# Moving the low part of half 0 of the 32-wide layer from the vector engine to GpSimd

**Profiler page.** How to read it: one execution, slowest core, us unless ns; L and a number is a source line. 1 busy time by engine, 2 the same in 40 slices (tenths; PEclk the granted TensorE clock), 3 DMA queues, 4 the chain that set the end, 5 groups by cost and what they waited for, 6 DMA issues and landing times. The chain is left out here.

```text
span 3414.1 us, 44327 instructions
## 1 busy us (share of the span) xinstructions
PE 2765.8 (81%) x17128; PEld 2145.9 (63%) x17128; DVE 1928.0 (56%) x2482; ACT 1436.8 (42%) x2425; POOL 799.9 (23%) x717
## 2 busy tenths in 40 slices
PE   0599996859657499579995899779996699999658
PEld 0244443436445499478985889669985687887435
DVE  5988776635535432345445355354553588788643
ACT  1777775632123122243324333253333465665322
POOL 2988601212214121000000000000000144444310
PEclk9999998979878799789998999889998899999879
DMA  9300005569533457867776777668867544342134
GB/s 190 85 9 15 24 0 147 176 140 198 140 90 85 89 131 169 208 170 164 182 185 183 162 183 170 177 154 191 199 151 202 101 71 73 61 69 40 63 90 95
DMA packets 343282, 429.69 MB, mean 126 GB/s; under 512 B 260726, under 2 KB 302326, under 8 KB 317710
## 3 DMA queue, kind: packets, MB, share of 16 engines
q1 hardware_dynamic: 342599, 422.08, 52.2%
q0 software_dynamic: 496, 5.01, 0.4%
HBM read 254.42 MB, written 164.42 MB: 123 GB/s over the span
## 5 line engine op out<-in xcount | busy, mean ns | idle before, releaser
L1177 DVE STREAM_TRANSPOSE spec_chan<-spec_form_in 128x1024 f32<-128x1024 f32 x256 | 491.9, 1945 | 64.5 <-PE fno_pz L1396 64.5
L1487 ACT ACTIVATE fno_act<-fno_pz 128x320 f32<-128x320 f32 x512 | 224.0, 437 | 607.5 <-PE fno_pz L1396 607.5
L1372 POOL TENSOR_SCALAR fno_minus<-fno_both 96x960 f32<-96x960 f32 x32 | 103.7, 3240 | 1344.3 <-DVE fno_both L1587 1344.3
L1579 DVE COPY fno_wfreq<-fno_pw 128x240 f32<-128x240 f32 x256 | 97.6, 395 | 470.2 <-PE fno_pw L1429 468.2
L1396 PEld LDWEIGHTS fno_pz<-spec_cols,spec_chan 128*128 128x128 f32 x3072 | 348.2, 192 | 12.3 <-issue 9.5
L1396 PE MATMUL fno_pz<-spec_cols,spec_chan 128*128 128x96 f32 x3072 | 350.0, 275 | 2.0 <-ACT spec_cols L1495 2.0
L1452 PE MATMUL fno_pz<-fno_act,fno_wt 128*40 128x64 f32 x2304 | 205.9, 264 | 148.9 <-DMA fno_act<-scratch_modes 106.4
L1715 POOL TENSOR_TENSOR head_hact_lo<-head_hact,head_hact_hi 128x512 fp32r<-128x512 f32 x128 | 228.0, 1784 | 401.7 <-DVE head_hact_hi L1862 401.7
L1429 PE MATMUL fno_pw<-fno_fw,fno_act 128*128 128x96 f32 x2560 | 303.4, 277 | 14.4 <-DVE fno_wfreq L1579 8.6
L1429 PEld LDWEIGHTS fno_pw<-fno_fw,fno_act 128*128 128x128 f32 x2560 | 291.4, 192 | 26.9 <-DVE fno_wfreq L1579 14.8
L1452 PEld LDWEIGHTS fno_pz<-fno_act,fno_wt 128*40 128x40 f32 x2304 | 198.2, 139 | 158.9 <-issue 143.5
(11 more groups left out here) (195 smaller groups left out, 4977.7 us busy)
## 6 DMA issues: line engine op xcount, KB each, us to landing
scratch_form<-fno_act SPq DMA_DIRECT2D x32, 2560.0 KB, 17.2
spec_form_in<-scratch_form SPq DMA_DIRECT2D x64, 1024.0 KB
fno_act<-scratch_modes SPq DMA_DIRECT2D x128, 180.0 KB
nca_raw<-scratch_xnp SPq DMA_DIRECT2D x66, 329.7 KB
fno_coef<-scratch_mixed SPq DMA_DIRECT2D x48, 360.0 KB, 10.8
spec_form_in<-scratch_form SPq DMA_DIRECT2D x32, 512.0 KB
fno_wt<-table_mix_w SPq DMA_DIRECT2D x32, 450.0 KB, 10.7
scratch_modes<-fno_both SPq DMA_DIRECT2D x64, 180.0 KB
```

Source lines behind the costliest of these rows:

```text
L1177: return nc.vector.transpose(chan[:, to * TR * PIX:(to + 1) * TR * PIX].rearrange("p (h q w) -> p h q w", h=TR, q=4), src)
L1487: nc.scalar.activation(act_b[:, n % 2, :, 4 * t:4 * t + 4], z, ACT.Silu if layer else ACT.Copy).then_inc(a_out, 1)
```

**Starting point.**

| what | value |
|---|---|
| median of 3 runs | 3396.33 us |
| profiled execution, its own time | 3415.88 us |
| its span in the trace | 3414.1 us |
| TensorE busy in the span | 81% |
| vector engine busy in the span | 56% |
| ScalarE busy in the span | 42% |
| GpSimd busy in the span | 23% |
| GpSimd low parts (line 1715), 128 of them | first at 2708.8 us, last at 3211.5 us |

**Task.**

```python
h = _gswish(_gconv1x1(h, fc1_w, fc1_b), betas[3])   # 4 groups of 10 channels -> 4 groups of 32
return _gconv1x1(h, fc2_w, fc2_b)                   # 4 groups of 32 -> 4 groups of 2
```

**Patch.** GpSimd makes the low part of both halves of a tile, in order, and the vector engine makes none. GpSimd now waits for the first half's high part and then for the second's, and from tile 2 on also for the projection of two tiles back, since it writes `hpart[1]` for half 0 as well.

```diff
             @block.gpsimd
             def _(pool):
                 for n in range(NT):
-                    pool.wait_ge(f_hi, 2 * n + 2)
-                    nc.gpsimd.tensor_tensor(hpart[1][:, n % 2, 1, :], hact[:, n % 2, 1, :], hpart[0][:, n % 2, 1, :].bitcast(F32), ALU.subtract).then_inc(f_lo[1], 1)
+                    if n >= 2:
+                        pool.wait_ge(p_done, n - 1)
+                    for s in range(2):
+                        pool.wait_ge(f_hi, 2 * n + s + 1)
+                        nc.gpsimd.tensor_tensor(hpart[1][:, n % 2, s, :], hact[:, n % 2, s, :], hpart[0][:, n % 2, s, :].bitcast(F32), ALU.subtract).then_inc(f_lo[s], 1)
...
                             nc.vector.tensor_copy(hpart[0][:, e % 2, s, :], hact[:, e % 2, s, :]).then_inc(f_hi, 1)
-                        dve.wait_ge(f_hi, 2 * e + 1)
-                        nc.vector.tensor_tensor(hpart[1][:, e % 2, 0, :], hact[:, e % 2, 0, :], hpart[0][:, e % 2, 0, :].bitcast(F32), ALU.subtract).then_inc(f_lo[0], 1)
```

**Predicted.** It took TensorE to bound tiles with inverse products, the vector engine those without, and GpSimd the end. Terms of -1, +0.3 and +1.1 us came to nearly nothing: 3397 us forecast, range 3387 to 3411.

**Outcome.** The edit hardly moved the run time (-0.33%).

The kernel after takes 3383.11 us, the median of 20 runs (3373.71 to 3393.03), against 3395.95 us for the kernel before in as many runs on the same chips (3384.06 to 3401.61). The ratio is 0.9967, with a 95% interval of 0.9956 to 0.9977: some 8 to 15 us faster. The profiled execution took 3390.45 us, with a span of 3388.7 us.

What follows compares the result with a forecast made beforehand.

Steps and rivals of the forecast that it cites:

- TensorE bounds the tiles with inverse products, and the vector engine's relief buys nothing there: Head, beside inverse products: TensorE busy 98.7 of 100 us, vector engine 79.9; taking work off the vector engine gains nothing.
- Without them TensorE needs 3.2 us a tile, and the vector engine sets the pace: Tiles without inverse products: TensorE needs 3.2 us, the vector engine sets the pace and loses 0.68 us a tile.
- GpSimd's load becomes 3.4 to 3.6 us a tile: Every head tile: one added GpSimd operation of 1.67 to 1.79 us brings its load to 3.4 to 3.6 us.
- Between 5 us gained and 5 us lost over seven units: Six tiles per unit without inverse products: buffers mostly absorb GpSimd's 1.8 us excess a unit; centred on 1 us gained.
- The end: +0.3 us over the last 23 steps and +1.1 us for the last tile: Head's end: GpSimd's 23 steps take 80.5 us against 80.2; the last tile's low parts, in sequence, finish 1.1 us later.
- The strongest way to a slower kernel, a real step of 3.8 us on GpSimd: Tiles without inverse products and last 23 steps: 3.8 us steps that buffers don't absorb give 3415 us; slower had chance 0.27.

**Why the prediction was wrong.**

The prediction was 3397 us, practically no change, with 3387 as the lower end. The kernel takes 3383.

**The main cause.** The change removes a collision between two engines, which gains 17.7 us, and gives 6.9 us of it back by loading GpSimd with the work. Both are times of the head, from ScalarE's first copy of `pz` to the last residual addition. Before, the vector engine's subtraction for half 0 (two inputs in SBUF, the on-chip memory) ran beside GpSimd's for half 1, which then took 1.67 us and not 1.28, and in ten tiles 3.52 us, with a wait of about 1.3 us on TensorE and a tile of 4.75 us and not 3.20. With that subtraction left out (zeros are multiplied in its place) and a transpose within a spare tile, of nearly its length (0.63 us), run instead, the head fell from 513.3 to 495.7 us, and that kernel took 3376.57 us, 0.9953 times before (0.9927 to 0.9979); with it dropped and nothing in its place the head fell to 495.6 us. The vector engine's load was therefore not what cost the time. With GpSimd doing both halves it is 502.5 us, 10.8 under before; with a transpose of 0.53 us put on the vector engine beside that, 505.4 us (3386.91 us for the kernel, 0.9981 times before, 0.9965 to 0.9998), so once GpSimd has both halves the relief is worth some 3 us of those 10.8. The 6.9 us are lost almost wholly behind the seventh unit: the last unit takes 51.8 us with the change and 48.4 with the 0.63 us operation, the stretch behind it 14.9 and 11.7.

**TensorE bounds the tiles with inverse products, and the vector engine's relief buys nothing there.** Right: they take 4.38 us before and after.

**Without them TensorE needs 3.2 us a tile, and the vector engine sets the pace.** The first half is right, the second wrong. Five of a unit's six such tiles already ran at 3.2 us before; one took 4.75, and what it waited for was one GpSimd operation of 3.52 us. A row that shows such a wait stood in the evidence: a pair of GpSimd operations that lasted 4.76 us together at 3188.43 us. It was one of 3.5 us and one of 1.27, and the prediction took both into a mean. The idle time in front of TensorE named GpSimd, which was right.

**GpSimd's load becomes 3.4 to 3.6 us a tile.** This is the step that failed. It doubled a duration of 1.67 to 1.79 us that held the disturbance by the very operation which the change takes away. Measured, a low part takes 1.317 us in the median, and four in a row 5.44 us: 2.7 us a tile, under TensorE's 3.2. With a small spare subtraction put ahead of each low part, the change otherwise in place, GpSimd needed 3.6 us a tile where it had no pause. That kernel took 3402.19 us, 1.0025 times before (1.0011 to 1.0038), and a unit 64.7 us, as against 64.6 before and 63.0 with the change. Its first seven units took 446.7 us and the kernel before 447.9: about the 1 us gained that the prediction counted for this load. What it had wrong was the load.

**Between 5 us gained and 5 us lost over seven units.** Mis-sized by that step: the first seven units gained 1.1 to 2.7 us each, some 12 us together (447.9 us before, 435.8 after, from first copy to the 113th).

**The end: +0.3 us over the last 23 steps and +1.1 us for the last tile.** This term is mis-sized at both places. GpSimd did not set the pace of the last unit before: 12 of its tiles followed each other at 3.2 to 3.4 us, about TensorE's pace, and three at 4.77. The last unit gained 1.4 us (53.2 to 51.8), and the stretch behind its last `pz` copy lost 2.7 us (12.2 to 14.9). There TensorE has only hidden layer and projection left, 2.3 us a tile, and GpSimd's 2.6 to 2.8 us for two halves is the longer; the prediction saw one tile's latency where four tiles are at GpSimd's pace. About 0.5 us of the 2.7 is TensorE's clock: from the end of the last low part to the start of the first of the last two additions it took 0.82 us before and 1.32 after. Busy times while the last products run, kernel before and then after (us, then PE, PEld, DVE, ACT, POOL, clock, DMA share, GB/s):

```profile
3213.00:3214.00 1.00, 0.73 (x2) 0.30 (x2) 0.03 (x1) 0.00 (x0) 0.15 (x1) 1.00 0.00 0
```

```profile
3187.50:3190.00 2.50, 2.44 (x4) 1.00 (x4) 0.00 (x0) 0.00 (x0) 1.20 (x1) 0.50 0.00 0
```

The granted clock is 1.00 in the first (2.4 GHz) and 0.50 in the second (1.2 GHz), after a stretch in which TensorE, waiting for GpSimd, was busy 3.14 of 5 us. With the spare subtractions on GpSimd the stretch behind the last copy took 18.7 us, a loss of 6.5 us against the 1.1 of the prediction.

**The strongest way to a slower kernel, a real step of 3.8 us on GpSimd.** It didn't come; the kernel with the spare subtractions shows that this side was real, 7 to 9 us slower at 3.6 us a tile already.

The Trainium skill, "SBUF — State Buffer", section "Who interferes with whom", says that a vector operation with two SBUF inputs, or a cast in its two-port mode, and a GpSimd operation that reads SBUF can't both have the port they share: the one that issues first holds it for its whole length. The traces agree in four places: GpSimd's 1.67 us beside the two-input operation and 1.28 without it, casts of up to 1.53 us beside GpSimd's low parts after the change where 0.42 is the median, a two-input operation of 1.67 us for 0.69 when it came second (in the kernel before, with that operation moved between the casts), and GpSimd's spare subtraction, on a tile that no cast touches, at up to 0.62 us beside casts and 0.42 elsewhere. By that rule alone the ten operations of 3.52 us would have ended near 1.7 us, as the 108 others did, since the first two-input operation ended then too, and the measurement decides: they ended only behind two casts and another two-input operation, by which they seem to have been passed over.

**What to carry to other kernels.**

Before multiplying the time of a GpSimd operation, see which vector operations run beside it and whether the change takes one of them away: here 1.67 us became 1.32. Where one of many like instructions lasts twice as long as the rest, look at it alone: ten of 128 carried most of what there was to gain. Work handed from the vector engine to GpSimd can pay even where the vector engine's load costs nothing, because a collision goes with it, whereas moving the operation in time only moved the collision: with the subtraction put between the vector engine's two casts the kernel took 3398.17 us, 1.0015 times before (0.9990 to 1.0040).

**What the runs showed that was not expected.**

- A GpSimd operation that waits seems to be passed over at times by several vector operations. At 2755.93 and at 2964.06 us of the kernel before, the vector engine's operations stand at the same distances from GpSimd's start (its low part 0.16 us ahead, the subtraction for `pz`'s low part 0.44 and the first cast 1.04 us behind), yet the first took 3.52 us while the casts ran undisturbed at 0.75, and the second 1.65 while the casts waited (1.23). What decides is open: no run here varied it by itself. An earlier start of GpSimd's work, or a gap on the vector engine, was not tried.
- A stream transpose within one SBUF tile (0.53 to 0.63 us, 128x352 and 128x448) left GpSimd's subtraction at 1.29 us in the median, where a subtraction of two SBUF tiles of 0.68 us brought it to 1.67. The subtraction for `pz`'s low part, with one input in PSUM (the matmuls' memory), took its usual 0.68 us beside GpSimd's and held none up, so the operation as such is not the reason. Whether it is the two inputs in SBUF or the tiles that both engines read was not varied for this subtraction.
- The casts of the kernel after take 0.55 us on the mean and 0.435 before, some 30 us in all over the head, and none of it shows in the time until the last unit (63.0 us a unit, as in the kernels where the casts kept their 0.43 to 0.44).
